# The output gate and the preparation of the recurrence's weights, moved from the recurrence into the norm and convolution stage

## The edit

The output gate is computed in the norm and convolution stage. Its first matmuls follow the third pass of column sums on TensorE, GpSimd does the clamps and the product, and ScalarE puts the parts of the two sigmoids between the four sigmoids of the convolution. The recurrence's weights are allocated outside it, their DMAs are issued at the start of norm and convolution, and GpSimd prepares them there. The weights of the later feed-forward get a semaphore of their own. The order of work inside the periods of the recurrence is as it was.

```diff
--- before.py
+++ after.py
@@ -157,7 +157,8 @@
         s.a = a
         s.spent = []
         s.x_in = [top.enter_context(nc.semaphore(f"x_in{b}")) for b in range(STREAM // BLOCK)]
-        s.out_done, s.gate_w_in = (top.enter_context(nc.semaphore(n)) for n in ("out_done", "gate_w_in"))
+        s.out_done, s.gate_w_in, s.wff_in, s.spike_w_in, s.weights_in = (
+            top.enter_context(nc.semaphore(n)) for n in ("out_done", "gate_w_in", "wff_in", "spike_w_in", "weights_in"))
         s.attn_w_in, s.ff_w_in = ([top.enter_context(nc.semaphore(f"{n}_w_in{k}")) for k in range(2)] for n in ("attn", "ff"))
         s.ps = top.enter_context(nc.psum_tensor("ps", [P, 8, 512], F32))
         s.xr_in = top.enter_context(nc.semaphore("x_region_in"))
@@ -185,6 +186,7 @@
             with ExitStack() as conv:
                 s.conv = sbuf(nc, conv, "conv_out", [P, STREAM])
                 s.leaky = sbuf(nc, conv, "leaky_conv", [P, STREAM])
+                recurrence_weights(nc, s, conv)
                 with ExitStack() as early:
                     s.x_full = sbuf(nc, early, "x_stream", [P, STREAM])
                     s.h_full = sbuf(nc, early, "h_stream", [P, STREAM])
@@ -214,6 +216,59 @@
 SH_A, SC_A, GATE_A, SH_B, SC_B, GATE_B = range(6)
 
 
+LOADS, GATE_LOADS, WFF_LOADS = 14, 5, 3
+STEP_ROWS = 64
+
+
+def recurrence_weights(nc, s, scope):
+
+    R, M = s.a["L0_attn_Wau"].shape[1], H // 2
+
+    def sb(name, shape):
+        return sbuf(nc, scope, "rc_" + name, shape)
+
+    s.w4 = sb("w4", [P, 4, H * DK])
+    s.wau = sb("wau", [P, R])
+    s.wad = sb("wad", [R + 1, H * DK])
+    s.wbeta = sb("wbeta", [P, H])
+    s.wbeta_rep = sb("wbeta_rep", [P, H, DK])
+    s.bsp = sb("bsp", [P, M])
+    s.bsp_blocks = sb("bsp_blocks", [P, M, P])
+    s.asp = sb("asp", [P, M])
+    s.asp_rows = sb("asp_rows", [P, STEP_ROWS])
+    s.bbeta = sb("bbeta", [P, M])
+    s.norm_w = sb("norm_w", [DK, H])
+    s.bau = sb("bau", [R, 1])
+    s.wo = sb("wo", [DK, H, D])
+
+
+def load_recurrence_weights(sp, s):
+
+    a, R, M = s.a, s.a["L0_attn_Wau"].shape[1], H // 2
+    for dst, src in ((s.wu1[:], a["L0_attn_Wu1"]), (s.wu2[:], a["L0_attn_Wu2"]),
+                     (s.gate_vecs[0:R, 0:1], a["L0_attn_bu1"].unsqueeze(1)),
+                     (s.gate_vecs[:, 1:2], a["L0_attn_bu2"].unsqueeze(1)),
+                     (s.gate_vecs[:, 2:3], a["L0_attn_ff_norm_w"].unsqueeze(1))):
+        sp.dma_start(dst, src).then_inc(s.gate_w_in, 16)
+    for n, name in enumerate(("Wspike", "Wq", "Wk", "Wv")):
+        sp.dma_start(s.w4[:, n, :], a["L0_attn_" + name]).then_inc(s.weights_in if n else s.spike_w_in, 16)
+    sp.dma_start(s.wau[:], a["L0_attn_Wau"]).then_inc(s.weights_in, 16)
+    sp.dma_start(s.wad[0:R, :], a["L0_attn_Wad"]).then_inc(s.weights_in, 16)
+    sp.dma_start(s.wad[R:R + 1, :], a["L0_attn_bad"].unsqueeze(0)).then_inc(s.weights_in, 16)
+    sp.dma_start(s.wbeta[:], a["L0_attn_Wbeta"]).then_inc(s.weights_in, 16)
+    sp.dma_start(s.wo[:], a["L0_attn_Wo"].rearrange("(n v) d -> v n d", v=DK)).then_inc(s.weights_in, 16)
+    sp.dma_start(s.bau[:], a["L0_attn_bau"].unsqueeze(1)).then_inc(s.weights_in, 16)
+    sp.dma_start(s.bsp[:], a["L0_attn_beta_spike"]).then_inc(s.weights_in, 16)
+    sp.dma_start(s.asp[:], a["L0_attn_alpha_spike"]).then_inc(s.weights_in, 16)
+    sp.dma_start(s.norm_w[:], a["L0_attn_head_norm_w"]).then_inc(s.weights_in, 16)
+    for e in range(2):
+        sp.dma_start(s.bbeta[DK * e:DK * e + DK, :], a["L0_attn_bbeta"][e:e + 1, :].broadcast_to([DK, M]))\
+          .then_inc(s.weights_in, 16)
+    for dst, src in ((s.wff[:, 0, :], a["L0_attn_Wff1"]), (s.wff[:, 1, :], a["L0_attn_Wff3"]),
+                     (s.wff2[:], a["L0_attn_Wff2"].rearrange("(k p) n -> p k n", p=P))):
+        sp.dma_start(dst, src).then_inc(s.wff_in, 16)
+
+
 def modulation(nc, s):
 
 
@@ -289,9 +344,14 @@
         vecs = sbuf(nc, c, "nc_vectors", [P, 6])
         norm_w = sbuf(nc, c, "nc_valid_norm_w", [P, NB])
         decay = sbuf(nc, c, "nc_decay", [P, 1])
+        R, M = a["L0_attn_Wau"].shape[1], H // 2
+        gu = sbuf(nc, c, "nc_gate_hidden", [R, REGION])
+        GB = (REGION - FIRST) // 2
+        GATES = [slice(FIRST + GB * b, FIRST + GB * b + GB) for b in range(2)]
         q = signals(nc, s, c, "nc", "vecs_in sums centered squares h squares_h rstd h_kept "
-                                 "conv sigmoid leak dve act")
+                                 "conv sigmoid leak g_mm g_in g_pre g_sig gu_ready pool dve act")
         banks = [ps[:, b, 0:BLOCK] for b in range(NB)]
+        gate_bank = lambda b: ps[:, NB + b, 0:GB]
         with nc.Block() as block:
             @block.sync
             def _(sp):
@@ -299,12 +359,39 @@
                 sp.dma_start(vecs[:, 1:2], a["L0_attn_conv_b"].unsqueeze(1)).then_inc(q["vecs_in"], 16)
                 sp.dma_start(vecs[:, 2:6], a["L0_attn_conv_w"].rearrange("c o k -> c (o k)"))\
                   .then_inc(q["vecs_in"], 16)
+                load_recurrence_weights(sp, s)
 
             @block.gpsimd
             def _(pool):
                 pool.wait_ge(q["h"], NB)
                 pool.tensor_copy(s.h[:], s.h_full[:, STREAM - REGION:STREAM]).then_inc(q["h_kept"], 1)
-                pool.wait_ge(q["h_kept"], 1)
+                own = Link(pool, q["pool"])
+
+                for b in range(2):
+                    pool.wait_ge(q["g_in"], b + 1)
+                    pool.tensor_scalar(s.gate[0:R, GATES[b]], gu[:, GATES[b]], SIG_MIN, None, ALU.max)\
+                        .then_inc(q["g_pre"], 1)
+
+                pool.wait_ge(s.weights_in, LOADS * 16)
+                for m in range(M):
+                    own(pool.tensor_scalar(s.bsp_blocks[:, m, :], s.ones_block, s.bsp[:, m:m + 1], None, ALU.mult))
+
+                for b in range(2):
+                    pool.wait_ge(q["g_sig"], b + 1)
+                    pool.tensor_tensor(gu[:, GATES[b]], gu[:, GATES[b]], s.gate[0:R, GATES[b]], ALU.mult)\
+                        .then_inc(q["gu_ready"], 1)
+
+                for k in range(2):
+                    own(pool.tensor_copy(s.asp_rows[:].rearrange("p (n k s j) -> p k n s j", k=2, s=2, j=2)[:, k],
+                                         s.asp[:, 2 * k:2 * k + 2].unsqueeze(1).unsqueeze(1)
+                                         .broadcast_to([P, STEP_ROWS // 8, 2, 2])))
+                own(pool.tensor_tensor(s.wo[:], s.wo[:], s.norm_w[:].unsqueeze(2).broadcast_to([DK, H, D]), ALU.mult))
+
+                for b in range(2):
+                    pool.wait_ge(q["g_in"], b + 3)
+                    pool.tensor_scalar(s.gate[:, GATES[b]], s.gate[:, GATES[b]], SIG_MIN, None, ALU.max)\
+                        .then_inc(q["g_pre"], 1)
+                own(pool.tensor_copy(s.wbeta_rep[:], s.wbeta[:].unsqueeze(2).broadcast_to([P, H, DK])))
 
             @block.tensor
             def _(pe):
@@ -313,6 +400,14 @@
                     for b in range(NB):
                         pe.wait_ge(ready or s.x_in[b], b + 1 if ready else 16)
                         pe.matmul(banks[b], s.ones[:], src[:, BLOCKS[b]], start=True, stop=True).then_inc(q["sums"], 1)
+                pe.wait_ge(q["h_kept"], 1)
+                pe.wait_ge(s.gate_w_in, GATE_LOADS * 16)
+                for b in range(2):
+                    pe.matmul(gate_bank(b)[0:R], s.wu1[:], s.h[:, GATES[b]], start=True, stop=True)\
+                      .then_inc(q["g_mm"], 1)
+                for b in range(2):
+                    pe.wait_ge(q["gu_ready"], b + 1)
+                    pe.matmul(gate_bank(b), s.wu2[:], gu[:, GATES[b]], start=True, stop=True).then_inc(q["g_mm"], 1)
 
             @block.scalar
             def _(act):
@@ -331,12 +426,48 @@
                     act.wait_ge(q["sums"], 2 * NB + b + 1)
                     own(act.activation(w2[:, BLOCKS[b]], banks[b], ACT.Ln, scale=1.0 / D, bias=1e-6))
                     act.activation(w2[:, BLOCKS[b]], w2[:, BLOCKS[b]], ACT.Exp, scale=-0.5).then_inc(q["rstd"], 1)
-                for b in range(NB):
+
+                def sigmoid(t):
+                    own(act.activation(t, t, ACT.Exp, scale=-1.0))
+                    own(act.activation(t, t, ACT.Ln, bias=1.0))
+                    return act.activation(t, t, ACT.Exp, scale=-1.0)
+
+                def conv_sigmoid(b):
                     act.wait_ge(q["conv"], b + 1)
-                    own(act.activation(w2[:, BLOCKS[b]], w2[:, BLOCKS[b]], ACT.Exp, scale=-1.0))
-                    own(act.activation(w2[:, BLOCKS[b]], w2[:, BLOCKS[b]], ACT.Ln, bias=1.0))
-                    act.activation(w2[:, BLOCKS[b]], w2[:, BLOCKS[b]], ACT.Exp, scale=-1.0)\
-                       .then_inc(q["sigmoid"], 1)
+                    sigmoid(w2[:, BLOCKS[b]]).then_inc(q["sigmoid"], 1)
+
+                def hidden_in(b):
+                    act.wait_ge(q["g_mm"], b + 1)
+                    act.activation(gu[:, GATES[b]], gate_bank(b)[0:R], ACT.Identity, bias=s.gate_vecs[0:R, 0:1])\
+                       .then_inc(q["g_in"], 1)
```

(142 more changed lines are left out.)

## The program it belongs to

```python
x = L0_attn_x                                    # (2, 2048, 128); 4 cores per batch, 512 own tokens each
mod = (_silu(L0_c) @ L0_wmod).reshape(...)       # shifts, scales and gates sa, ca, ga, sb, cb, gb
h = _layernorm(x) * (1 + ca) + sa
x = x + ga * _L0_attn_ref(h, ...)
h = _layernorm(x) * (1 + cb) + sb
x = x + gb * _L0_ffn_ref(h, ...)                 # six layers of windowed attention and feed-forward

def _L0_attn_ref(x, ...):
    h = _rms(x, norm_in_w)
    conv = depthwise causal convolution of h over 4 tokens, + conv_b
    h = silu(conv)
    q, k = h @ Wq, h @ Wk  (normalised per head);  v = h @ Wv
    drive = h @ Wspike
    alpha_base = silu(h @ Wau + bau) @ Wad + bad;  beta_base = h @ Wbeta + bbeta
    def step(s, mem):                            # a scan over all tokens
        mem = 0.9 * mem + dt
        spike = mem > 0.5;  mem = mem - spike * 0.5
        alpha = sigmoid(at + alpha_spike * spike)
        beta = sigmoid(bt + sum(spike * beta_spike)) * active
        s = s * alpha
        s = s + (beta * kt) * (vt - kt @ s)
        out = qt @ s
    y = _rms(y, head_norm_w)
    gate = sigmoid(silu(x @ Wu1 + bu1) @ Wu2 + bu2)      # the output gate; x is h of the caller
    y = x + y @ Wo * gate
    z = _rms(y, ff_norm_w)
    return y + silu(z @ Wff1) * (z @ Wff3) @ Wff2
```

## The kernel as it stood

| what | value |
|---|---|
| time, median of 3 runs | 1504.81 us (1503.25 to 1522.0) |
| profiled execution, span of the slowest core | 1504.3 us |
| spans of the 8 cores | 1492.3 to 1504.3 us |
| VectorE (DVE) busy | 1170.8 us, 78% |
| TensorE matmul (PE) busy | 1193.0 us, 79% |
| ScalarE (ACT) busy | 868.2 us, 58% |
| GpSimd (POOL) busy | 716.9 us, 48% |
| mean granted TensorE clock of the cores | 0.856 to 0.868 of full speed |

### Its profile

The page is one execution under the profiler, slowest core; times in us unless marked ns, Lnnn a source line. Parts: engine busy times, 40 slices in busy tenths (PEclk is TensorE's granted clock), DMA queues, the critical chain, the costliest instruction groups (busy, mean ns, idle before and its releaser), DMA issues. The chain is left out here.

```text
span 1504.3 us, 54277 instructions; the slowest of 8 cores (1492.3 to 1504.3 us)
## 1 busy us (share of the span) xinstructions
PE 1193.0 (79%) x22822; PEld 880.8 (59%) x22822; DVE 1170.8 (78%) x3011; ACT 868.2 (58%) x1817; POOL 716.9 (48%) x687
## 2 busy tenths in 40 slices
PE   4045788888888898988875788888888888898875
PEld 2024666666666677766642466666566566665663
DVE  4668898999889898874225899998799888898871
ACT  4135665555556566664323467777677666776662
POOL 0225676666667776667212444443443444344420
PEclk9556787887878888988767899999999999999995
DMA  2300000000000000000023011131131131211010
GB/s 55 63 0 2 3 4 4 3 4 3 4 3 4 3 4 4 5 4 4 4 78 104 11 29 30 30 104 29 29 103 30 29 104 29 82 50 29 18 41 8
DMA packets 23364, 43.18 MB, mean 29 GB/s; under 512 B 4849, under 2 KB 15537, under 8 KB 22354
## 3 DMA queue, kind: packets, MB, share of 16 engines
q1 hardware_dynamic: 23122, 39.71, 9.0%
HBM read 22.27 MB, written 0.26 MB: 15 GB/s over the span
## 5 line engine op out<-in xcount | busy, mean ns | idle before, releaser
L2063 PE MATMUL ps<-layer_wqkv,xs 128*128 128x512 f32 x392 | 191.7, 617 | 20.9 <-DVE k_parts L2347 6.7
L1460 DVE TENSOR_TENSOR_SCAN ps<-small_consts,ps 128x64 f32<-128x64 f32 x512 | 149.9, 293 | 22.9 <-DVE rc_resets L1414 0.9
L547 POOL TENSOR_TENSOR rc_state_decayed<-rc_state,rc_p 128x256 f32<-128x256 f32 x128 | 92.5, 723 | 88.8 <-DVE rc_state L1475 87.6
L2047 POOL TENSOR_TENSOR pr<-pr,rs 128x1024 f32<-128x1024 f32 x32 | 60.8, 1902 | 133.8 <-DVE rs L2417 133.8
L2063 PEld LDWEIGHTS ps<-layer_wqkv,xs 128*128 128x128 f32 x392 | 70.5, 196 | 87.9 <-issue 86.5
L1447 DVE TENSOR_TENSOR ps<-rc_thresholds,ps 128x60 f32<-128x60 f32 x512 | 112.8, 220 | 10.5
L2258 ACT ACTIVATE pt<-ps 64x512 f32<-64x512 f32 x128 | 75.5, 590 | 58.0 <-PE ps L2126 55.7
L2037 POOL TENSOR_TENSOR qr<-qr,q_parts 128x1024 f32<-128x1024 f32 x32 | 76.6, 2394 | 52.3 <-DVE q_parts L2347 52.3
L2041 POOL TENSOR_TENSOR kr<-kr,k_parts 128x1024 f32<-128x1024 f32 x33 | 77.7, 2355 | 47.9 <-DVE k_parts L2347 47.4
L2114 PE MATMUL ps<-kt,qt 128*64 128x64 f32 x2048 | 69.7, 228 | 29.4 <-DVE qt L2409 15.1
L2210 ACT ACTIVATE squares<-ps 128x1024 f32<-128x1024 f32 x65 | 66.5, 1023 | 41.5 <-PE ps L2063 40.4
(11 more groups left out here) (321 smaller groups left out, 3496.1 us busy)
## 6 DMA issues: line engine op xcount, KB each, us to landing
vs<-vs SPq DMA_DIRECT2D x33, 384.0 KB, 3.5
layer_wqkv<-in_wqkv SPq DMA_DIRECT2D x6, 1536.0 KB, 8.2
vs<-vs SPq DMA_DIRECT2D x32, 128.0 KB, 3.4
layer_wo_pairs<-in_wo SPq DMA_DIRECT2D x6, 512.0 KB, 8.2
layer_w<-in_w SPq DMA_DIRECT2D x6, 341.0 KB, 7.3
layer_w<-in_w SPq DMA_DIRECT2D x6, 192.0 KB, 6.7
x_stream<-in_x SPq DMA_DIRECT2D x4, 256.0 KB, 5.8
gate_wff<-in_L_attn_Wff SPq DMA_DIRECT2D x3, 256.0 KB, 4.5
```

Source lines behind the costliest of these rows:

```text
L547: return pool.tensor_tensor(out, x, y, ALU.mult)
L1460: dve.tensor_tensor_scan(links[:, to:to + SCAN], s.ratios, links[:, link(k):link(k) + SCAN], 0.0, ALU.mult, ALU.add).then_inc(q["resets"], 1)
L2063: ins = pe.matmul(ps[:, bank0 + m, :], xs[:, j % 2, HALO:HALO + TILE], wqkv[:, l % 2, col + 512 * m:col + 512 * m + 512], start=True, stop ...
```

## Timing with the edit

New time over old: 0.986, so faster.

The changed kernel takes 0.986 of the time before, 95% interval 0.9827 to 0.9892: about 21 us less, 16 to 26 us by the interval. The median of its four runs is 1495.63 us, but in two of them (1506.54 and 1514.2 us) the cores of one die ran at a lower clock, so these are left out of the ratio; the other two took 1482.96 and 1484.72 us.

What follows compares the result with a forecast made beforehand. The prediction took VectorE's serial compare and scan chain to pace the recurrence's start. Its terms: 1504.8 - 21.5 (19.0 pause, 2.5 spike weights) + 1.0 charge = about 1484 us, 1.4% less, range 1478 to 1491 us.

Steps and rivals of the forecast that it cites:

- The pause of VectorE ahead of the second half's seeds goes, 19.0 us: Start of the recurrence: VectorE's 19.01 us standstill before 86.6 us, waiting for ScalarE's seeds, nearly all goes.
- The wait for the spike weights goes, 2.5 us: Start of the recurrence: TensorE waited for these weights from 55.60 to 58.26 us; loaded early, they save another 2.5 us.
- The moved work fits beside VectorE's convolution, at a charge of 1 us: Norm and convolution: at most 9.51 us of ScalarE's and 16.88 us of GpSimd's work fits beside VectorE, costing 1 us.
- The pause is a wait for the second half's seeds: Start of the recurrence: VectorE's 19.01 us standstill was put down to ScalarE writing these seeds only after weights, preparation and gate.
- Everything behind moves up by as much: After the recurrence's start: a pipeline paced by VectorE, so all later work should come 21.5 us earlier.
- The way to slower: the moved work runs in series with VectorE's chain: Norm and convolution: at most 26.4 us added against 21.5 us saved, about 1510 us; slower by over 2% had chance 0.02.

## Looking back

### Why the prediction was right in its direction and size, and which terms were off

The kernel became faster, to 0.986 of the time before (0.9827 to 0.9892), and the time forecast, 1484 us, lies between the runs of 1482.96 and 1484.72 us. The main cause: before the change all engines of the recurrence stood behind a serial head of loads, GpSimd's preparation and the gate, and VectorE, whose chain of compares and scans paces the start, stood still in it. With that work out of the head VectorE's waits for seeds fall from 21.4 to 1.8 us (core 4), and the stretch from its first instruction to the first state update from 116.8 to 95.6 us (median of the cores), while its busy time there stays at 83.6 us. When the seeds of the second half were written ahead of the head and all else was left in it, the first state update came 7.5 us earlier though TensorE began its work behind the gate no earlier. The moved work costs 4.0 us in VectorE's chain of the norm and convolution stage. That the forecast met the time to about 1 us is in part luck: the sum came out 3.2 us too high where it applies, at the second half's thresholds, and the gain at the end came out larger again for reasons that are not shown.

Step by step:

- *The pause of VectorE ahead of the second half's seeds goes, 19.0 us.* It went entirely. The size was that of the slowest core; over the 8 cores the pause was 16.1 to 19.0 us before, and from the first to the second half's thresholds the median fell from 23.0 to 6.0 us, 17.05 us less.
- *The wait for the spike weights goes, 2.5 us.* Measured: from VectorE's first instruction of the recurrence to its first thresholds 6.1 us before and 3.1 us after, 3.0 us less.
- *The moved work fits beside VectorE's convolution, at a charge of 1 us.* This was the term that was sized wrong: VectorE's chain, from its first convolution instruction to the last scan, grew from 22.88 to 26.9 us, 4.0 us on every core. The stage's end moved by only 2.75 us (median; 3.9 us from the slowest core before to the slowest after), because the chain began 1.25 us earlier, which is not shown to come from the change. ScalarE's share did fit. GpSimd's wide instructions stretched VectorE's: the last block's three multiply-adds from 2.33 to 4.22 us, a clamp from 0.43 to 1.04 us. With GpSimd's moved instructions cut to 8 columns and all else in place, both were back at 2.33 and 0.43 us and the chain at 22.9 us. An idle GpSimd and an idle ScalarE were counted as free room alike, and only ScalarE was. Together with the pause, which was taken from the slowest core, this makes the sum too high at the second half's thresholds: 17.05 + 3.0 - 2.75 = 17.3 us (16.05 us with the 4.0 us that the moved work cost) against 19.0 + 2.5 - 1.0 = 20.5 us forecast.
- *The pause is a wait for the second half's seeds.* True of the instruction that ended it, too narrow as a cause. With these seeds written first and all else left alone, VectorE stood still for 9.2 us at the first seeds of group 1, which need a projection that stood behind the gate; the first state update came 7.5 us earlier, not 18.4. The sum did not suffer, since the change takes away what stood ahead of both.
- *Everything behind moves up by as much.* The first state update came 18.4 us earlier, the last VectorE instruction of the kernel 18.7 us (medians). In between the gain is 16.0 us when the 13th of the 16 groups begins its state updates and 15.2 us at the end of the recurrence. Up to the 13th group the step holds for the partial edits too: with the seeds alone moved the gain was 7.5 us at the first update and 8.8 us there, with loads and preparation 8.6 and 8.8 us, with the gate 11.1 and 10.2 us. Behind it that order is lost: at the last store these three stand at 13.1, 15.4 and 14.0 us, beside a higher granted clock from 620 to 780 us (0.79 to 0.82, against 0.78 before and with the whole change). Whether the clock is the cause is not shown, and the difference between 18.7 us in the profiled runs and about 21 us in the ratio is left unexplained.
- *The way to slower: the moved work runs in series with VectorE's chain.* It did so for 4.0 us of at most 26.4 us.

Moved alone, loads and preparation bring 8.55 us at the first state update and the gate 11.05 us; both are needed for the 18.4 us there. By the whole time the gate alone, 0.9885 of the time before (0.986 to 0.9909), is not told apart from the whole change, 0.986 (0.9827 to 0.9892).

On the stretched instructions the Trainium skill, SBUF — State Buffer, section "Who interferes with whom", says that GpSimd and VectorE share a pair of memory ports, which a VectorE instruction needs when it has two inputs in SBUF (against a GpSimd instruction that reads SBUF) or runs in a mode that uses two ports, and that the later of the two then waits for the whole of the other. This trace agrees in part: the clamp that began at 43.56 us, during GpSimd's product that ran until 44.32 us, took 1.04 us. By that rule it would take those 0.76 us and its own 0.43 us, 1.19 us by this estimate. But a multiply-add that began at 49.07 us, just before GpSimd's clamp at 49.09 us, took 1.04 us in place of 0.75 us though it was the earlier of the two, and another, begun at 34.69 us behind a clamp at 34.67 us, was done in 1.00 us, before that clamp ended. GpSimd's times in a profile are rough, so which of two that close came first is not certain; that VectorE's instruction was done before GpSimd's in both does not fit a wait for the whole of it.

### What to carry to other kernels

The profile puts a pause of the pacing engine down only to the instruction that ended it: before a single signal is moved ahead, follow what the paused engine needs next, since the next thing may stand behind the same head. Serial set-up at the head of a pipelined stage is worth what the pacing engine waits for it (here 19.6 us), if the stage before has idle engines to take it. But idle time of GpSimd beside a VectorE chain has a price in VectorE's own instructions; here 14.8 us of GpSimd work cost 4.0 us. Measure such a price as the length of the chain itself, from its first instruction to its last: the end of the stage moved by 2.75 us only, since its beginning differs from run to run. Judge a change of 1% by a point in the trace shortly behind it, on all cores, as well as by the whole time; by the end of the recurrence gains of 7.5 and 18.4 us had become 13.1 and 15.2 us.

### What the runs showed of the hardware

- Beside VectorE's convolution GpSimd was slowed in turn: the four instructions that spread the spike weights took 2.70 us in the recurrence before and 3.93 us beside the convolution, while VectorE's multiply-adds next to them kept their 2.33 us. So which of the two is stretched changes from one pair of instructions to the next.
- Cores that ran the same changed program reached the first state update within 2.8 us of one another (152.5 to 155.3 us), and their last VectorE instruction within 17 us (1462.7 to 1479.8 us). The quickest, core 6, had a mean granted TensorE clock of 0.885, the others 0.863 to 0.871. So a part of each core's time far from the change moves by as much as the change is worth.
